# A graph layer with routed experts: the last stage joined to the main block, filler matmuls on PE, and the node addend moved to DVE

**Profile.** How to read it: one execution, slowest core, us unless ns; L and a number is a source line. 1 busy time by engine, 2 the same in 40 slices (tenths; PEclk the granted TensorE clock), 3 DMA queues, 4 the chain that set the end, 5 groups by cost and what they waited for, 6 DMA issues and landing times. The chain is left out here.

```text
span 1308.3 us, 19375 instructions
## 1 busy us (share of the span) xinstructions
PE 1019.3 (78%) x6254; PEld 612.5 (47%) x6254; DVE 791.5 (61%) x1985; ACT 689.2 (53%) x938; POOL 923.5 (71%) x976
## 2 busy tenths in 40 slices
PE   8937888888988888887656788787878787871873
PEld 6723444444444444444323455454545454551541
DVE  7745555555555555554455667877667787763662
ACT  5714776676767777775223534444444444400772
POOL 4057777777777777777777777777777777773675
PEclk9968999999999999998878878989889898965897
DMA  8885555665555565554565555556555555476461
GB/s 291 290 257 153 161 163 163 169 183 164 161 166 159 166 172 159 162 159 128 134 152 160 152 154 154 152 154 164 154 154 170 161 159 158 139 220 182 153 194 47
DMA packets 140193, 218.92 MB, mean 167 GB/s; under 512 B 23189, under 2 KB 108125, under 8 KB 140096
## 3 DMA queue, kind: packets, MB, share of 16 engines
q0 software_dynamic: 47344, 129.40, 34.5%
q1 hardware_dynamic: 92752, 88.32, 24.1%
HBM read 181.19 MB, written 38.41 MB: 168 GB/s over the span
## 5 line engine op out<-in xcount | busy, mean ns | idle before, releaser
L811 POOL DMA_INDIRECT msg<-y_dram,src_i x831 | 798.0, 960 | 297.9 <-issue 244.0
L1078 DVE TENSOR_TENSOR msg<-msg,banks 128x1024 f32<-128x1024 f32 x210 | 256.0, 1219 | 370.2 <-DMA msg<-y_dram,src_i 356.5
L1372 ACT ACTIVATE msg<-msg 128x1024 f32<-128x1024 f32 x210 | 222.0, 1057 | 430.2 <-DVE msg L1078 429.7
L876 PE MATMUL banks<-w_edge,attr_sb 64*128 64x256 f32 x1680 | 262.5, 434 | 207.4 <-DVE msg L1078 205.6
L876 PEld LDWEIGHTS banks<-w_edge,attr_sb 64*128 64x128 f32 x1680 | 161.3, 202 | 301.1 <-DVE msg L1078 165.8
L914 PE MATMUL banks<-node_rows 128*128 128x512 f32 x392 | 192.9, 615 | 0.0
L890 PE MATMUL banks<-msg,mask 128*32 128x256 f32 x1680 | 147.8, 427 | 0.0
L914 PEld LDWEIGHTS banks<-node_rows 128*128 128x128 f32 x392 | 70.5, 193 | 77.4 <-issue 65.7
L1372 ACT ACT_TABLE_LOAD x79 | 101.4, 1283 | 1.4
L899 PE MATMUL banks<-window,place_mask 128*128 128x256 f32 x280 | 90.2, 450 | 0.0
L1690 POOL DMA_INDIRECT out<-result,node x64 | 63.5, 991 | 35.3 <-DVE result L1817 18.9
(11 more groups left out here) (207 smaller groups left out, 1331.9 us busy)
## 6 DMA issues: line engine op xcount, KB each, us to landing
attr_sb<-in_attr SPq DMA_DIRECT2D x140, 192.0 KB
msg<-y_dram,src_i POOLq DMA_INDIRECT x831
sorted_in<-empty_row SPq DMA_DIRECT2D x16, 650.0 KB
slot_rows<-sorted_in SPq DMA_DIRECT2D x16, 520.0 KB, 4.0
node_rows<-xt_dram SPq DMA_DIRECT2D x49, 128.0 KB
xt_dram<-msg SPq DMA_DIRECT2D x12, 512.0 KB, 4.3
y_dram<-msg SPq DMA_DIRECT2D x12, 512.0 KB, 4.1
mix_xt<-xt_dram SPq DMA_DIRECT2D x15, 384.0 KB
```

The costliest lines, as they stand in the source:

```text
L811: pool.indirect_dma_start(msg[:, c, g, :], None, y_dram, bass.IndirectOffsetOnAxis(ap=src_i[:, n * GROUPS + g:n * GROUPS + g + 1], axis=0) ...
L876: ins = pe.matmul(banks[:, a, g * D:(g + 1) * D], attr_sb[rows, s % 2, k, g, :], w_edge[rows, :], start=True, stop=True)
L1078: dve.tensor_tensor(m, m, banks[:, 0:2, :], ALU.add).then_inc(msg_added, 1)
L1372: act.activation(msg[:, c, :, :], msg[:, c, :, :], ACT.Silu).then_inc(silu_done, 1)
```

**Old kernel.**

- runs before: 1311.36, 1316.41, 1313.65 us
- profiled execution: 1309.84 us, span 1308.3 us
- PE: 1019.3 us busy (78%)
- DVE: 791.5 us busy (61%)
- ACT: 689.2 us busy (53%)
- POOL: 923.5 us busy (71%)
- DMA: 218.92 MB, mean 167 GB/s

**Reference program.**

```python
xn = layernorm(x)                                   # x: 6250 nodes x 256
# 1. messages over 106250 edges, summed by target, normed
m = silu(concat(xn[src], edge_attr) @ W + b)
agg = layernorm(segment_sum(m, dst)) * gamma + beta
# 2. linear attention over all nodes, 8 heads of 64
q, k, v = split(xn @ Wqkv.T); k, v = norm(k), norm(v)
att = (q @ (k.T @ v per head) / n) @ Wout.T + bout
x = x + agg + att
# 3. each node goes to one of 32 experts
xf = layernorm(x); e = argmax(xf @ router_w.T + router_b)
x = x + relu(relu(xf @ W1[e] + b1[e]) @ W2[e] + b2[e])
```

**Change tried.** Five things. (1) The main block goes straight on into the last stage on every engine; the buffers of that stage are laid into the message ring. The branch for more slot tiles and the repair branch come after it, one behind the other, and the repair branch now repeats the last stage itself. (2) POOL scatters all 49 node tiles in one loop, three at a time as their slots are made. (3) The input rows and the biases are no longer added by PE in PSUM, but by DVE in two additions a batch; the input rows have a load and a semaphore of their own, issued later. (4) The dots of keys and values are done per head, 64 by 64. (5) At the end of most loop steps PE multiplies the identity by a constant row into a part of a bank that nobody reads.

```diff
         def c_mix(pe, n, k, tiles, m=CB):
-                pe.matmul(out_j, c_buf.bias_rows[:, :], c_buf.bias[:, :], start=True, stop=False)
-                pe.matmul(out_j, ident[:, :], c_buf.x_rows[:, j, :], start=False, stop=False)
                 for h in range(KC):
                     ins = pe.matmul(out_j, c_buf.mix_xt[:, j, h * P:(h + 1) * P], c_buf.w_mix[:, h, :],
-                                    start=False, stop=(h == KC - 1))
+                                    start=(h == 0), stop=(h == KC - 1))
...
+        def c_load_rows(sp, n, k, m=CB):
+            if later(k):
+                sp.wait_ge(S.rows_added, k)
+            sp.dma_start(c_buf.x_rows[:, 0:m, :], x_tiles[:, bass.ds(n * CB, m), :]).then_inc(S.rows_landed, 16)
+
+        def c_rows_bias(dve, k, m=CB):
+            dve.wait_ge(S.rows_landed, k * 16 + 16)
+            dve.tensor_tensor(c_buf.x_rows[:, 0:m, :], c_buf.x_rows[:, 0:m, :], c_buf.bias[:, None, :].to_broadcast([P, m, D]),
+                              ALU.add).then_inc(S.rows_biased, 1)
...
         def c_sum(dve, n, k, m=CB):
...
             ins.then_inc(S.mix_read, 1)
+            dve.wait_ge(S.mix_read, k + 1)
+            dve.wait_ge(S.rows_biased, k + 1)
+            rows = node_rows[:, bass.ds(n * CB, m), 0:D]
+            dve.tensor_tensor(rows, rows, c_buf.x_rows[:, 0:m, :], ALU.add).then_inc(S.rows_added, 1)
...
                     def dots(t):
-                        for q in range(PAIRS):
-                            ins = pe.matmul(banks[:, 7, q * P:(q + 1) * P], scaled_v[:, t % KV, q * P:(q + 1) * P],
-                                            kv[:, t % KV, INNER + q * P:INNER + (q + 1) * P], start=(t == 0 and q == 0), stop=True,
-                                            skip_group_check=True)
+                        for h in range(HEADS):
+                            lanes = slice(h % 2 * DH, (h % 2 + 1) * DH)
+                            head = slice(h * DH, (h + 1) * DH)
+                            ins = pe.matmul(banks[lanes, 7, head], scaled_v[:, t % KV, head], kv[:, t % KV, INNER + h * DH:INNER + (h + 1) * DH],
+                                            start=(t == 0 and h < 2), stop=True, skip_group_check=True)
...
+                    def keep_busy(n):
+                        s, k = divmod(n - SS_LAG, QUADS)
+                        if n < MIX_DOTS:
+                            pe.matmul(banks[:, 6, 0:D], ident[:, :], iota[:, :], start=True, stop=True)
+                        elif k < QUADS - 1:
+                            for _ in range(FILLERS):            # FILLERS = 2
+                                pe.matmul(banks[:, 4 + s % 2, D:2 * D], ident[:, :], iota[:, :], start=False, stop=True, skip_group_check=True)
...
+                        if KV_AT <= n < NC - 2:
+                            keep_busy(n)
...
                 def _(pool):
                     pool.wait_ge(slots_emptied, 16 * EMPTIES)
-                    for t in range(EARLY):
+                    for t in range(NT):
                         if t % CB == 0 and t // CB < CN:
                             pool.wait_ge(S.slots_made, 2 * (t // CB + 1))
-                        scatter_rows(pool, t, scattered_early)
+                        scatter_rows(pool, t)
+                    run_pool(pool, 0, MAIN)
...
                     c_spread(pe, b + 1)
+                    begin_tensor(pe, 0)
+                    run_tensor(pe, 0, MAIN)
...
                     c_slots(dve, b + 1, b + 1, C_LAST)
+                    begin_vector(dve, 0)
+                    run_vector(dve, 0, MAIN)
...
+            more = nc.values_load(more_i[0:1, 0:1], min_val=0, max_val=1)
+            with nc.If(more):
...
             any_missed = nc.values_load(miss_i[0:1, 0:1], min_val=0, max_val=1)
             with nc.If(any_missed):
...
```

More of the change, by code:

```diff
@@ L717, in program, with in_ring @@
             PLACE, COPY_WINDOW, ADD_BLOCK = 5, 4, 6
+            RING = 16
+            HALF = RING // 2
+            LOAD = 4
+            PICKED = 4
+            ITERS = SLOT_TILES // RING
+            assert SLOT_TILES == ITERS * RING
+            MAIN = ITERS - 1
+            tile_expert = sb_b("tile_expert", [P, SLOT_TILES], I32)
+            reused = 0
+            def in_ring(shape):
+                nonlocal reused
+                begin, reused = reused, reused + int(np.prod(shape))
+                assert reused <= RING_CHUNKS * GROUPS * D
+                names = "abc"[:len(shape)]
+                return ring[:, begin:reused].rearrange(f"p ({' '.join(names)}) -> p {' '.join(names)}", **dict(zip(names[1:], shape[1:])))
@@ new lines, in program @@
+            b1_summed = sem("b1_summed")
+            b1_made = sem("b1_made")
+            rows_landed = [sem(f"rows_landed{part}") for part in range(RING // LOAD)]
+            result_stored = [sem(f"result_stored{q}") for q in range(HALF // 2)]
+            weights_picked = sem("weights_picked")
+            slots_normed = sem("slots_normed")
+            slots_turned = sem("slots_turned")
+            slots_t_made = sem("slots_t_made")
+            hidden_summed = sem("hidden_summed")
+            hidden_t_made = sem("hidden_t_made")
@@ new lines, in program, with run_sync, load @@
+            result_summed = sem("result_summed")
+            result_made = sem("result_made")
+            def run_sync(sp, begin, end, done=0):
+                def load(i, part, first=False):
+                    if not first:
+                        sp.wait_ge(result_made, (i + done) * HALF + (part + 1) * LOAD // 2 - HALF)
+                    sp.dma_start(slot_rows[:, part * LOAD:(part + 1) * LOAD, :],
+                                 slot_tiles[:, bass.ds(i * RING + part * LOAD, LOAD), :]).then_inc(rows_landed[part], 16)
+                for part in range(RING // LOAD):
+                    load(begin, part, first=(begin + done == 0))
+                if begin + 1 < end:
+                    with sp.Fori(begin + 1, end) as i:
+                        for part in range(RING // LOAD):
+                            load(i, part)
@@ new lines, in run_pool @@
+            def run_pool(pool, begin, end, done=0):
+                with pool.Fori(begin, end) as i:
+                    for c in range(RING):
+                        if c % 2 == 0:
+                            pool.wait_ge(result_made, (i + done) * HALF + c // 2 + 1)
+                            pool.sem_inc(tick, 1)
+                        pool.indirect_dma_start(out, bass.IndirectOffsetOnAxis(ap=node[:, c % HALF:c % HALF + 1], axis=0), result[:, c % HALF, :], None,
+                                                bounds_check=NT * P - 1, oob_is_err=False).then_inc(result_stored[c % HALF // 2], 16)
+                for q in range(HALF // 2):
+                    pool.wait_ge(result_stored[q], 2 * 2 * 16 * (end + done))
@@ new lines, in run_tensor, with turn, first_layer, second_layer @@
+            def run_tensor(pe, begin, end, done=0):
+                def turn(i, q, first=False):
+                    pe.wait_ge(slots_normed, (i + done) * HALF + q + 1)
+                    if not (first and q < 2):
+                        pe.wait_ge(slots_t_made, (i + done) * HALF + q - 1)
+                    for a in range(2):
+                        for k in range(KC):
+                            cols = slice(k * P, (k + 1) * P)
+                            ins = pe.transpose(banks[:, q % 2, a * D + k * P:a * D + (k + 1) * P], slot_xf[:, q % 2, a, cols], ident[:, :])
+                    ins.then_inc(slots_turned, 1)
+                def first_layer(i, q, first=False):
+                    pe.wait_ge(slots_t_made, (i + done) * HALF + q + 1)
+                    pe.wait_ge(weights_picked, (i + done) * HALF + q + 1)
+                    if not (first and q < 2):
+                        pe.wait_ge(hidden_t_made, (i + done) * HALF + q - 1)
+                    for k in range(KC):
+                        for a in range(2):
+                            ins = pe.matmul(banks[a * HID:(a + 1) * HID, 2 + q % 2, 0:P], weights[:, q % PICKED, a, k * HID:(k + 1) * HID],
+                                            slot_xt[:, q % 2, a, k * P:(k + 1) * P], start=(k == 0), stop=(k == KC - 1))
+                    ins.then_inc(hidden_summed, 1)
+                def second_layer(i, q, first=False):
+                    if not (first and q < 2):
+                        pe.wait_ge(result_made, (i + done) * HALF + q - 1)
+                    pe.wait_ge(chosen_spread, (i + done) * HALF + q + 1)
+                    for a in range(2):
+                        rows = slice(a * HID, (a + 1) * HID)
+                        pe.matmul(banks[:, 4 + q % 2 * 2 + a, 0:D], chosen_rows[rows, q % PICKED, :], b2_split[rows, :], start=True, stop=False)
+                    pe.wait_ge(hidden_t_made, (i + done) * HALF + q + 1)
+                    for a in range(2):
+                        rows = slice(a * HID, (a + 1) * HID)
```

(178 more changed lines are left out.)

335 lines of the change are left out of this document (67 added, 268 removed).

**Forecast.** POOL was taken to bound the kernel almost end to end. The border's 9 us gain less 2.2 us for the second branch made a net gain of about 6.5 to 7 us: 1306.8 us, range 1299 to 1314.

**After the run.** The kernel needs nearly the same time, 0.22% more.

The changed kernel takes 1315.37 us (median of 37 runs, 1309.29 to 1319.28), the kernel before 1311.94 us beside it (37 runs). The ratio is 1.0022, with a 95% interval of 1.0012 to 1.0031: slightly slower. The profiled execution took 1314.51 us, with a span of 1312.9 us.

What follows compares the result with a forecast made beforehand.

Steps and rivals of the forecast that it cites:

- POOL sets the time: Whole kernel: POOL bounds it almost end to end; 831 loop gathers take 0.96 us each, only 8.8 us waits for PE.
- the border: Before the last stage: POOL stands idle 12.90 us; in one block its last slot scatter starts near 1191, 9 us earlier.
- DVE has 25 us free and takes two additions a batch: In the loop: DVE's free time takes the two additions; no cost to POOL's gathers was counted.
- the border took 2.2 us, which I estimate comes back: At the end, where the second branch now stands: 2.2 us from the slots to POOL's next scatter is lost again.
- filler matmuls cost nothing while PE keeps up: In the loop: one filler a step takes up to 14 us in the first half, about as much as PE's slack.
- strongest rival: Loop's first half: fillers make PE the bound, 0.2 us a step over 105 steps, giving 1328 us; no separate chance given.
- a faster TensorE clock has nothing to give in the loop: In the loop: POOL's gathers set the pace, with only 8.8 us of idle time waiting for PE to free a slot.

**Why the prediction was wrong.**

It said 1306.8 us, a gain of about 7; the measured time is 1315.37 us against 1311.94, 0.22% slower. The main cause: the change does save 11.6 us where the last stage begins, but loses 7.9 us in the loop of gathers, because DVE's two new additions hold POOL up, and 8.9 us behind the last output scatter, in a longer drain of POOL and in PE's jumps over two branches that are not taken.

**Right: POOL sets the time and the border was on the path.** The prediction put POOL's last slot scatter 9 us earlier. From the last gather's end to that scatter's start the stretch fell from 75.04 to 65.82 us, by 9.2. Another 2.4 us came that were not counted: in the changed code ACT copies the first two pairs' expert weights before the slots are loaded (from 1195.79 us; before, from 1209.09 us, behind its first copy of turned slots), and PE's first products no longer wait for them, 1.24 us before. This is read from the timeline; no run took it apart. The description of the diff ahead of the prediction leaves this out, and says of these functions that only their counts change.

**Wrong: "DVE has 25 us free and takes two additions a batch."** Free time on DVE was taken as the price, which makes it zero. The price was paid by POOL. Both additions read two operands from SBUF, and a gather that started while one ran stood until 0.82 us after its end: up to 1.66 us in place of 0.95. The loop is POOL's, gather behind gather with 0.30 us between, so the delays add up: the mean gather rose from 960 to 970 ns and the stretch from 1050.85 to 1058.70 us. With the additions back on PE, and all else of the change kept, the stretch was 1050.38 us and the kernel took 1308.6 us, 0.9973 of the kernel before (0.995 to 0.9995). The gathers read their indices from SBUF, and 132 of them that ran beside DVE's large addition alone, which reads one operand from PSUM, took at most 0.955 us. The Trainium skill's page "SBUF — State Buffer", section "Who interferes with whom", says that a DVE instruction with two SBUF inputs contends with a GpSimd instruction that reads SBUF; the trace agrees, by those numbers. The same section of the Trainium skill reports a probe in which `tensor_tensor` did not stall DMA, and infers a reason for it; here such additions held gathers issued from POOL, and the measurement decides.

This price could have been read before. In the trace of the kernel before, gathers that started while DVE multiplied two operands from SBUF took up to 1.46 us and ended 0.82 us after it as well. From that an estimate follows: POOL starts a gather every 1.25 us, and one that starts while DVE has r us left is late by r less 0.13 us, as 0.82 us plus r stand in place of its 0.95. Over an addition of 0.96 us that is 0.28 us on average, or some 8 us for the 29 additions that started before the last gather ended.

**Wrong in size: "the border took 2.2 us, which I estimate comes back".** The border's price was read where much of it was hidden: POOL's drain there ended at 1183.65 us, 8.2 us after its last scatter, and cost nothing, as the slots were made only at 1186.27. Behind the last output nothing hides such work, and the stretch there was 8.9 us longer than before. Two parts are shown. Jumps over the two branches: without them the stretch behind the last output scatter is 11.91 us in place of 18.49, and the kernel takes 1307.99 us, 0.997 of the kernel before (0.9949 to 0.9992). And POOL's drain, 9.30 us in all seven kernels with the joint block, 6.11 us in the kernel before; why it is longer was not found, only that it does not hang on the branches. Shortening the branch that is jumped over cut its jump from 5.14 to 3.07 us in the profile. From 1295 us to the end the changed kernel has ten packets on the instruction queues, all of them from 1307.7 us on; in all traces jumps of 2.9 us and more have such packets inside them, and those of 0.34 to 0.36 us none. The Trainium skill's page "Runtime: NRT & Kernel Launch", section "Instruction fetch mechanics", says that a taken branch whose target is not among the instructions already fetched waits for a fetch; the trace agrees, by those packets. Why the first jump took 0.36 us and no fetch in two kernels and 3.4 to 4.4 us in four others stays open.

**Right in the wrong way: "filler matmuls cost nothing while PE keeps up".** The strongest rival, fillers that make PE the bound of the loop's first half, did not come: PE was busy 92.66 of 100 us, and the gathers waited 8.5 us for it in all, against 8.8 before. But the changed kernel is not the same without them: it took 1320.51 us (1.0052, 1.0035 to 1.007), about 4 us more by the ratios. In its profile the gathers' stretch was 1065.37 us, against 1058.70 with fillers, at a granted clock of 0.74 and 0.80 of 2.4 GHz in two windows where it was 0.86 and 0.91 with fillers. That execution was the slowest of nine, and 3.8 us of its time are longer jumps at the end, so what the fillers gain in the loop is not shown. With the additions on PE the stretch was 1050.54 us without fillers and 1050.38 with them, so there "a faster TensorE clock has nothing to give in the loop" held. Whether it fails where DVE's additions collide with gathers, as the longer stretch suggests, and how the clock would change the places of these collisions, stays open.

**The sum.** Forecast: 9 less 2.2, or about 7 us gained. In the two profiles: -9.2 at the border, -2.4 by ACT's early copies, -0.6 elsewhere, +7.9 in the loop, +8.9 at the end, +4.6 in sum. Putting right one of the two losses turns the sign: with the additions back on PE alone, and with the two branches left out alone, the kernel is faster than the kernel before (0.9973 and 0.997). With the additions back on PE and the fillers gone as well it is not clear of it, 0.9985 (0.9968 to 1.0003).

**What to carry to other kernels.**

Before work is moved to an engine with free time, ask what its instructions hold while they run: here some 30 DVE additions of two SBUF operands lengthened the loop of the engine that sets the time by 7.9 us, though DVE itself had a fifth of its time free. Such a price may already stand in the trace: look for the longest instructions of the engine that sets the time and for what ran beside them. A border between blocks is priced where its parts are exposed; behind the last output nothing hides a drain or a jump over untaken code, so one should look there for what the trace counts as no engine's work. When a loop is paced back to back by one engine, its mean instruction time times its count is the first number to compare.

**What the runs showed that was not expected.**

- A gather that meets one of DVE's additions of two SBUF operands took up to 1.66 us in place of 0.95; all 17 gathers that took over 1.0 us and started while one ran ended 0.82 us after DVE's end.
- POOL's drain at the end of a block took 9.30 us in seven kernels, to within 2 ns, and 6.11 us at the end of the kernel before, with all its transfers landed.
- PE's jump over a branch that is not taken cost between 0.34 and 5.14 us; the two jumps together were worth 6.6 us of the end.
- The changed kernel was 0.3% faster with matmuls that nobody reads than without them, though PE was not what the loop waited for; by what way was not shown.
